# Second-norm statistics of all batches ahead of the first router, and a chunk's outputs turned inside the next chunk

### What does this kernel compute?

```python
sa, ca, ga, sb, cb, gb = split(silu(c) @ wmod)          # per batch; |ga|, |gb| at least 0.25
h = layernorm(x) * (1 + ca) + sa
x = x + ga * causal_attention_with_rope(h)              # 16 heads of 8
h = layernorm(x) * (1 + cb) + sb
p = softmax(h @ wg.T)                                   # router, 8 experts
w = top-2 of p, divided by their sum, 0 elsewhere
y = sum over e of w[:, e] * ((silu(h @ w1[e].T) * (h @ w3[e].T)) @ w2[e].T)
x = x + gb * y
```

### What does the change do?

All four batches' statistics come ahead of the first router in VectorE's list, and GpSimd, ScalarE and TensorE get lists in that order; GpSimd makes the residues of batch 1 ahead of `w2_lo`. In the chunks, the turning of the outputs (TensorE), the final add (VectorE) and the store move into the next chunk, behind its step 2; the loops over chunks have their first turn written out.

```diff
@@ sync
-            with sp.Fori(0, NCH - 1) as i:
+            def next_wb(i, first=False):
                 for e in range(E):
                     sp.wait_ge(S["gw_done"], NF * i + (2 * e + 2))
                     load_wb(i + 1, e)
-                store(i)
+                    if e == E // 2 - 1 and not first:
+                        store(i - 1)
+            next_wb(0, first=True)
+            with sp.Fori(1, NCH - 1) as i:
+                next_wb(i)
+            store(NCH - 2)
             store(NCH - 1)
@@ gpsimd
-            for b in range(3):
+            for b in range(B):
                 rstd_of(pool, b, B + b + 1)
                 shift_of(pool, B + b)
             h2_lo_of(0)
-            rstd_of(pool, 3, 2 * B)
-            shift_of(pool, 2 * B - 1)
+            h2_lo_of(1)
             weight_lo(2, w2_hi, w2_lo, 3)
-            for b in range(1, B):
+            for b in range(2, B):
                 h2_lo_of(b)
@@ scalar
             norm_rows2(0)
+            evacuate_ctx2(3)
             modulate_h2(0)
             norm_rows2(1)
-            evacuate_ctx2(3)
             router_exp(0)
@@ vector
-            for b in range(3):
+            for b in range(B):
                 second_norm_stats(b)
             for b in range(B):
                 read_logits(b)
                 router(b)
-                if b == 0:
-                    second_norm_stats(3)
...
+            def finish_out(i):
+                dve.wait_ge(S["y_tp"], i + 1)
+                dve.wait_ge(out_written, 16 * i + START)
+                nc.vector.tensor_tensor(o_sb[:], ps[:, 5, :].rearrange("p (a d) -> p a d", a=CB),
+                                        x_sb[:, ds(CB * i, CB), :], ALU.add).then_inc(S["o_ready"], 1)
+
+            def chunk(i, first=False, last=False):
                 for f in range(NF):
+                    if f == OUT_TURN + 1:
+                        if not first:
+                            finish_out(i - 1)
+                        nc.vector.tensor_copy(gb_now[:], ...)
...
-                dve.wait_ge(S["y_tp"], i + 1)
-                dve.wait_ge(out_written, 16 * i + START)
-                nc.vector.tensor_tensor(o_sb[:], ...)
@@ tensor
             for b in range(3):
                 turn_ctx2(b)
                 project_out(b)
+            turn_ctx2(3)
             turn_norm(0)
-            turn_ctx2(3)
+            project_out(3)
             router_logits(0)
             turn_norm(1)
-            project_out(3)
             router_logits(1)
...
+            def turn_out(i):
                 pe.wait_ge(S["y_evac"], i + 1 + START)
                 pe.wait_ge(S["o_ready"], i + START)
                 for a in range(CB):
                     last = tp(ps[:, 5, a * P:(a + 1) * P], y_sb[:, a * P:(a + 1) * P], identf[:])
                 last.then_inc(S["y_tp"], 1)
+
+            def chunk(i, first_chunk=False, last_chunk=False):
+                for f in range(NF):
+                    down(i, f)
+                    if f == OUT_TURN and not first_chunk:
+                        turn_out(i - 1)
+                    if f + AHEAD < NF:
+                        up(i, f + AHEAD)
+                    elif not last_chunk:
+                        up(i + 1, f + AHEAD - NF)
```

More of the change, by code:

```diff
@@ L259, in build @@
         ROUTE_STEPS = 10
+        OUT_TURN = 2
         N_WEIGHT_DMAS = 9
@@ L893, in keep_lo @@
                                         ALU.subtract).then_inc(S["glo_done"], 1)
-            def chunk(i, last=False):
-                nc.vector.tensor_copy(gb_now[:], gb_chunk[:].rearrange("p b k -> p (b k)")[:, ds(i, 1)]
-                                      ).then_inc(S["gb_cur"], 1)
-                for f in range(NF):
+            def finish_out(i):
[4 more added lines that the diff above has]
+            def chunk(i, first=False, last=False):
+                for f in range(NF):
+                    if f == OUT_TURN + 1:
+                        if not first:
+                            finish_out(i - 1)
+                        nc.vector.tensor_copy(gb_now[:], gb_chunk[:].rearrange("p b k -> p (b k)")[:, ds(i, 1)]
+                                              ).then_inc(S["gb_cur"], 1)
                     if f + SPLIT_AHEAD < NF:
@@ L911, in chunk @@
                         gate(i + 1, f + AHEAD - NF)
-                dve.wait_ge(S["y_tp"], i + 1)
-                dve.wait_ge(out_written, 16 * i + START)
-                nc.vector.tensor_tensor(o_sb[:], ps[:, 5, :].rearrange("p (a d) -> p a d", a=CB),
-                                        x_sb[:, ds(CB * i, CB), :], ALU.add).then_inc(S["o_ready"], 1)
             for f in range(AHEAD):
@@ L920, in _ @@
                 keep_lo(0, f)
-            with dve.Fori(0, NCH - 1) as i:
+            chunk(0, first=True)
+            with dve.Fori(1, NCH - 1) as i:
                 chunk(i)
             chunk(NCH - 1, last=True)
+            finish_out(NCH - 1)
         @block.tensor
@@ L1193, in _ @@
                 up(0, f, first=True)
-            with pe.Fori(0, NCH - 1) as i:
+            chunk(0, first_chunk=True)
+            with pe.Fori(1, NCH - 1) as i:
                 chunk(i)
             chunk(NCH - 1, last_chunk=True)
+            turn_out(NCH - 1)
 def constants():
```

### What does the profiler show before the change?

The page is one execution under the profiler, slowest core; times in us unless marked ns, Lnnn a source line. Parts: engine busy times, 40 slices in busy tenths (PEclk is TensorE's granted clock), DMA queues, the critical chain, the costliest instruction groups (busy, mean ns, idle before and its releaser), DMA issues.

```text
span 874.4 us, 15179 instructions
## 1 busy us (share of the span) xinstructions
PE 790.2 (90%) x5440; PEld 466.0 (53%) x5440; DVE 667.8 (76%) x1020; ACT 553.2 (63%) x1063; POOL 373.9 (43%) x378
## 2 busy tenths in 40 slices
PE   5987799999999999999999987479999999999997
PEld 4553344444444444444444325467787787877875
DVE  5899588888888888888888805767777767677775
ACT  3940677777777777777777785555555555555553
POOL 5780131213312122121231345546676766766764
PEclk9995699999999999999999999669999999999998
DMA  6495510111101111011110000052222132131200
GB/s 221 153 316 186 183 38 4 40 40 41 39 3 40 40 40 40 3 40 40 40 39 3 3 2 1 0 97 68 62 70 72 48 84 71 61 72 63 69 25 12
DMA packets 33113, 53.98 MB, mean 62 GB/s; under 512 B 4768, under 2 KB 14496, under 8 KB 32544
## 3 DMA queue, kind: packets, MB, share of 16 engines
q1 hardware_dynamic: 31312, 50.48, 20.6%
q10 hardware_dynamic: 1744, 2.73, 0.9%
HBM read 37.34 MB, written 15.34 MB: 60 GB/s over the span
## 4 chain that ended last, share of the span: by engine, by line
PE 45%; POOL 21%; issue 13%; ACT 9%; DVE 9%; DMA 1%; POOLq 0%; DVEq 0%; ACTq 0%; SPq 0%
POOL gw_f L507 19%; PE ps L1033 15%; PE ps L1055 15%; PE ps L997 8%; ACT probs L595 6%; DVE neg L775 5%; PE ps L1003 2%; DMA x_sb<-in_x 1%; PE ps L960 1%; PE ps L1018 1%; PE ps L961 1%; ACT k L561 1%; ACT xn L630 1%; ACT g_hi L671 1%; PE ps L954 1%
## 5 line engine op out<-in xcount | busy, mean ns | idle before, releaser
L775 DVE TENSOR_REDUCE neg<-ps 128x2 f32<-128x1024 f32 (+3 forms) x320 | 344.8, 1115 | 57.8 <-PE ps L997 36.6
L595 ACT ACTIVATE probs<-ps 128x512 f32<-128x512 f32 (+2 forms) x640 | 320.5, 555 | 106.1 <-PE ps L1055 98.3
L441 POOL TENSOR_SCALAR_AFFINE_SELECT probs<-probs 128x512 f32<-128x512 f32 x128 | 81.2, 635 | 357.4 <-ACT probs L595 357.4
L507 POOL TENSOR_TENSOR gw_f<-g_f,wb 128x512 f32<-128x512 f32 x128 | 187.1, 1476 | 98.7 <-DVE g_f L887 98.6
L1055 PE MATMUL ps<-q,k 64*128 64x512 f32 (+3 forms) x768 | 154.7, 426 | 19.0 <-ACT probs L595 13.4
L1033 PE MATMUL ps<-probs,v_unit 128*32 128x512 f32 (+3 forms) x1536 | 165.8, 504 | 0.3 <-POOL probs L441 0.2
L892 DVE TENSOR_TENSOR g_lo<-gw_f,g_hi 128x512 fp32r<-128x512 f32 x128 | 115.6, 904 | 53.8 <-ACT g_hi L671 53.6
L1055 PEld LDWEIGHTS ps<-q,k 64*128 64x128 f32 x768 | 69.8, 188 | 146.7 <-ACT probs L595 132.6
L997 PE MATMUL ps<-k,q 64*128 64x512 f32 (+2 forms) x640 | 127.6, 429 | 7.6 <-DVE neg L775 7.3
L671 ACT ACTIVATE g_hi<-gw_f 128x512 fp32r<-128x512 f32 x128 | 80.7, 632 | 73.8 <-POOL gw_f L507 66.9
L667 ACT ACTIVATE s_f<-ps 128x512 f32<-128x512 f32 x128 | 75.8, 592 | 58.4 <-PE ps L1157 58.4
(11 more groups left out here) (115 smaller groups left out, 719.3 us busy)
## 6 DMA issues: line engine op xcount, KB each, us to landing
wb<-expert_w SPq DMA_DIRECT2D x64, 256.0 KB, 3.3
q<-q_split SPq DMA_DIRECT2D x64, 104.0 KB
k<-k_split SPq DMA_DIRECT2D x64, 96.0 KB
q_split<-qk_hi SPq DMA_DIRECT2D x16, 256.0 KB, 3.9
k_split<-qk_hi SPq DMA_DIRECT2D x16, 256.0 KB, 3.9
x_sb<-in_x SPq DMA_DIRECT2D x4, 512.0 KB, 4.5
q_split<-qk_lo SPq DMA_DIRECT2D x8, 256.0 KB, 3.9
k_split<-qk_lo SPq DMA_DIRECT2D x8, 256.0 KB, 4.0
```

The lines of the kernel that those rows point to most:

```text
L507: nc.gpsimd.tensor_tensor(gw_f[:, f % AHEAD, :], g_f[:, f % AHEAD, :], wb[:, f // 2, :], ALU.mult).then_inc(S["gw_done"], 1)
L595: nc.scalar.activation(probs[:, q % BUFS, heads[0]:heads[-1] + 1, off:], ps[:, at % SCORE_RING, 0:len(heads) * (CH - off)].rearrange("p (h ...
L775: nc.vector.tensor_reduce(dst, src, axis=X, op=ALU.max, negate=True).then_inc(S["emptied"], 1)
```

### How fast was the old version?

| | |
|---|---|
| median of 3 runs | 876.54 us (876.48 to 878.57) |
| the profiled execution's own time, and its span | 876.46 us, 874.4 us |
| TensorE (PE) busy | 790.2 us, 90% |
| VectorE (DVE) busy | 667.8 us, 76% |
| ScalarE (ACT) busy | 553.2 us, 63% |
| GpSimd (POOL) busy | 373.9 us, 43% |

### What was predicted before the run?

The prediction took the router stretch and the expert chunks each to be bound by a chain of in-order engines, not one engine's sum. 876.5 us less 6 (router) and 3.5 (chunk boundaries) gave 867.0 us, range 862 to 872.5.

### What happened to the run time?

The kernel now needs 1.4% more time.

The changed kernel takes 889.91 us (median of 4 runs, 888.44 to 891.42) against 877.56 us (876.48 to 878.99): a ratio of 1.014, 95% interval 1.0115 to 1.0165. It is slower by 12 us, where 867 us was forecast.

The account below looks back on a forecast made before the run.

Parts of the forecast that it names:

- the final add now sits in that loop: Expert chunks, loop of VectorE, GpSimd and ScalarE: for the add, 3.5 us of gain counted in place of 4.0 us.
- That wait does not go: Chunk ends: TensorE's 1.52 us wait for y_sb stays, as the next chunk's first down projection needs the same eviction.
- The gain from turning inside the chunk: Seven chunk boundaries: each loses the 0.57 us turn, 4.0 us in all, with TensorE absorbing turns out of its 1.52 us wait.
- The router part: Router stretch: statistics in front bring the first expert matmul about 6 us earlier, out of ScalarE's 8.79 us wait.
- The residues of batch 0: Router stretch: these, and so batch 1's modulation, come about 5 us later than before.
- GpSimd's wait for batch 3: Router stretch: the wait for batch 3's moments shrinks from 8.54 us to some 4 us.
- the first expert matmul: End of the router stretch: it starts near 576 instead of 581.93, about 6 us earlier.
- The stated other side: Chunks and router: turns only move, add delays seven chunks about 0.7 us, router gain eaten; 881 us, slower given 0.03.

### Why was the prediction wrong?

The main cause, outright: the final add, VectorE's addition of x to a chunk's turned outputs, was put one step too early in VectorE's list of the next chunk. In each chunk it makes the eviction of `y_sb` come 1.3 us later, TensorE's wait at the end of a chunk grows from 1.5 to 2.4 us, and TensorE's clock then falls to 1.2 GHz for some 3.4 us. With the add moved back by one step, and nothing else, the changed kernel took 871.9 us in place of 889.9 us; with the add (and its store) alone moved into the next chunk, the kernel before took 891.0 us, in one run, in place of 876.3 us.

- **The cost of the add, "the final add now sits in that loop", counted as 0.5 us in all.** This is the step that failed. The loop is VectorE's product, GpSimd's weighing, ScalarE's rounding, VectorE's residue, and steps go through it in pairs: GpSimd weighs two steps back to back (2.92 us), then waits 1.23 us while VectorE waits for ScalarE. The add and the copy of gb (0.68 and 0.14 us) stood in front of work that was ready, so step 7 came too late to follow step 6 at once: step 6 went through alone, and from there the pairs were 7 with 8 up to 17 with 18, where they had been 6 with 7 up to 16 with 17. The eviction comes behind the residue of step 17, the next chunk's second step. Before, VectorE's wait of 1.25 us stood two operations ahead of that residue; now it stands right in front of it, and the residue itself, which now starts while GpSimd is weighing, takes 1.08 us in place of 0.68 us. From the chunk's first weighing (step 4) to the eviction it took 31.26 us (667.32 to 698.58) in place of 29.93 us (667.16 to 697.09). So 0.82 us put in early in a chunk came out as 1.3 us at its end, in each of six chunks. With the add one step later the pairs ended with 16 and 17 again, and TensorE's wait was 1.5 to 1.6 us.
- **What the longer wait set off.** Nothing in the prediction allowed for the clock. In the changed kernel it fell behind each of the six waits of 2.35 to 2.48 us, and matmuls then started 0.42 us apart in place of 0.23 us. With 1.4 us of idle matmuls put into that wait the clock stayed at 2.4 GHz and a chunk took 35.9 us in place of 37.5 us; the kernel took 878.6 us. So of the 2.43 us that a chunk lost against the 35.07 us of before, 1.59 us were the clock; the other 0.84 us are the 1.3 us of delay less the 0.48 us that the boundary gained without the turn. The Trainium skill, "TensorE: Matmul & The Clock Gate", Part 1, says that a hardware block sets the clock "based on how busy the PE has been recently"; the trace agrees so far as the clock fell behind these waits and did not with matmuls in their place.
- **"That wait does not go" was right.** The next chunk's first down projection writes the bank that `y_sb` is read from, and in the changed kernel that is where TensorE waits.
- **The gain from turning inside the chunk (4.0 us, absorbed out of TensorE's wait) came and went.** The boundary did get shorter: from the eviction to the first weighing it took 4.67 us with the add well placed, in place of 5.12 us, 0.45 us of the 0.57 us forecast. But the chunk as a whole took 35.0 us against 35.07 us before, because 0.41 us were lost again at steps 6 and 7. Behind step 2 VectorE waits 0.75 us for ScalarE's silu of TensorE's newest product, so the loop still follows TensorE there, and a turn that delays TensorE delays the loop. With the turn behind step 8 and the add at step 10 a chunk took 34.8 us, so some of it was absorbed; the two moves were not tried one by one. The prediction took the wait at the chunk's end for slack that TensorE has all along the chunk.
- **The router part: right in kind, 6 us said, 3.5 us measured (0.9 to 4.2 us by the interval).** Alone it took 872.8 us against 876.3 us. The residues of batch 0 came 5.0 us later, as said (553.83 in place of 548.83), and GpSimd's wait for batch 3 shrank further than said, to 1.81 us. But the first expert matmul came at 578.06 and not near 576. In the trace, w2_lo now runs beside the second router, and one step of that router (on `rank`, 128x512) took 1.64 us in place of 0.69 us while w2_lo itself took 5.85 us in place of 4.96 us. The Trainium skill, "GPSIMD Engine Reference", section 1 (Specifications), says that GpSimd's SBUF interfaces are shared with VectorE, with contention where VectorE's instruction has two SBUF inputs; these times agree. No run took that overlap away by itself, so what it cost at the first expert matmul is not shown.
- **The sum.** Against the trace before, the first eviction came 1.70 us earlier (625.25 against 626.95), the second chunk took 0.76 us more, the five after it 12.12 us more, and the rest to the end 2.02 us more: 13.2 us, the difference of the spans (887.6 - 874.4). The first eviction gained less than the first expert matmul's 3.9 us, as the clock fell from 590.5 to 594 us in the first chunk; with the router part alone it did not fall there, and that eviction came 3.4 us earlier (623.55).
- **The stated other side** (turns that only move, 0.7 us of add in each of seven chunks, router gain eaten, 881 us) was near the 0.84 us that a chunk lost beside the clock; it lacked the clock, and the router did gain.

### What carries over to other kernels?

Where several in-order engines run a loop with work a few steps ahead, place an added operation in a slot where the engine's list waits anyway, and look at which step it delays: a shift by one step can put the loop's wait right ahead of what another engine is waiting for. Price a wait of TensorE not by its length alone: read the granted clock behind it, since here 0.9 us more of waiting cost 1.6 us more by the clock. A wait at the end of a stage is not slack at its beginning; look whether the other engines follow TensorE at the place where work is to be put.

### What did the runs show of the hardware?

- Waits of TensorE of up to 1.66 us between chunks were never followed by a fall of the clock in the seven traces; those of 2.35 to 2.48 us were, in six of six in the changed kernel and in five of six with the add alone. The sixth, of 2.43 us like others, was not: the length of a wait does not settle it alone, and what else does was not tried. Around 2 us it went either way: in the first chunk four waits of 2.10 us had a fall behind them and three of 2.01 us had none, and with the turn behind step 8 the clock fell at a wait of 1.96 us in the last chunk.
- Each fall between chunks held for some 3.4 us, though TensorE was at work meanwhile. It cost 1.6 us a chunk in the changed kernel (37.50 - 35.91), and 1.25 us with the add alone (37.61 - 36.36).
- Idle matmuls bought time: 42 of them (six in each of seven chunks), whose result nothing reads, made the changed kernel 11 us faster (889.9 to 878.6 us).
- Where a residue of VectorE and a weighing of GpSimd overlapped, the one that started second took longer: 1.08 us for a residue that started at 697.58 beside a weighing in progress; 0.68 us for one that started at 696.49, ahead of a weighing at 696.64, which then took 1.65 us where others took 1.29 us.
